# One queue and two engines in the per-source sums of a graph network's last layer

## The diff under test

All 128 partitions of a group's rows are loaded by one issue on SyncE's queue, so each buffer's semaphore counts one landing and not two. ScalarE's block is removed. VectorE does the subtraction, with the operands so arranged that the result is the same, for the group two ahead; in each of its steps it comes first, then the addition of the previous group's sums, then the one-hot of the group two ahead. Before, the one-hot came ahead of the addition.

```diff
@@ flow_sums, block.sync
                     sp.wait_ge(S["sums"], k.back4)
-                    sp.dma_start(row[0:64, k.h4, :, :].rearrange("p j c -> p (j c)"),
-                                 rows[k.span(1), 0:64].rearrange("a p f -> (a p) f")).then_inc(in_[k.h4], 16)
+                    sp.dma_start(row[0:P, k.h4, :, :].rearrange("p j c -> p (j c)"),
+                                 rows[k.span(1), 0:P].rearrange("a p f -> (a p) f")).then_inc(in_[k.h4], 16)
@@ block.tensor
-                    pe.wait_ge(in_[k.h4], k.landed(2))
+                    pe.wait_ge(in_[k.h4], k.landed(1))
@@ block.scalar
-            @block.scalar
-            def _(act):
-                act.sem_inc(S["rel"], CREDIT)
-
-                def load(k):
-                    act.wait_ge(S["sums"], k.back4)
-                    act.dma_start(row[64:P, k.h4, :, :].rearrange("p j c -> p (j c)"),
-                                  rows[k.span(1), 64:P].rearrange("a p f -> (a p) f")).then_inc(in_[k.h4], 16)
-
-                def relative(k):
-                    act.wait_ge(in_[k.h4], k.landed(2))
-
-                    act.wait_ge(S["hot"], k.back4)
-                    nc.scalar.activation(rel[:, k.h4, :], row[:, k.h4, :, H], ACT.Identity,
-                                         bias=a.baseB[:, k.span(1)], scale=-1.0).then_inc(S["rel"], 1)
-
-                def step(at):
-                    if at(0):
-                        relative(at(0))
-                    if at(3):
-                        load(at(3))
-
-                passes(act, step, ahead=3)
@@ block.vector
-                for n in ("hot", "added"):
+                for n in ("rel", "hot", "added"):
                     dve.sem_inc(S[n], CREDIT)
+
+                def relative(k):
+                    dve.wait_ge(in_[k.h4], k.landed(1))
+
+                    dve.wait_ge(S["hot"], k.back4)
+                    nc.vector.tensor_scalar(rel[:, k.h4, :], row[:, k.h4, :, H], a.baseB[:, k.span(1)], -1.0,
+                                            ALU.subtract, ALU.mult).then_inc(S["rel"], 1)
@@ block.vector, step
                         begin = dve.value_load(win[0:1, at(-1).span(1)], min_val=0, max_val=NP - AWIN)
                     if at(2):
-                        one_hots(at(2))
+                        relative(at(2))
                     if at(-1):
                         add_sums(at(-1), begin)
+                    if at(2):
+                        one_hots(at(2))
```

## The computation

```python
def direction(mask, w1, b1, g1, be1, w2, b2, g2, be2):
    attn = _masked_softmax(logits, mask[:, None])
    h = attn * flow_in
    h = _block(h, w1, b1, g1, be1)
    h = _block(h, w2, b2, g2, be2)
    h = jnp.where(mask[:, None], h, 0.0)
    return jax.ops.segment_sum(h, row, num_segments=n)
flow_d2t = direction(row < col, ...)
flow_t2d = direction(row > col, ...)
flow_total = jnp.concatenate([flow_t2d, flow_d2t], axis=1)
```

## Baseline

| | before |
|---|---|
| time, median of 3 | 7320.57 us (7316.58 to 7324.79) |
| the profiled execution's own time | 7343.05 us |
| its span in the trace | 7341.3 us |
| the stage of the 204 groups, first to last matmul | 6390.1 to 7268.3 us |
| busy in the whole span: PE / DVE / ACT / POOL | 73% / 68% / 30% / 45% |

### Profiler output for the unedited kernel

One profiled execution on the slowest core, in us unless ns is written; L12 is line 12 of the kernel. 1 busy time (PEld: TensorE's weight loads), 2 busy tenths in 40 slices (PEclk: granted clock), 3 DMA queues, 4 the chain that ended last, 5 costly groups with the idle time before them and its releaser, 6 DMA issues. The chain is left out here.

```text
span 7341.3 us, 151131 instructions
## 1 busy us (share of the span) xinstructions
PE 5346.7 (73%) x39221; PEld 4522.2 (62%) x39221; DVE 4976.8 (68%) x18021; ACT 2182.0 (30%) x5581; POOL 3299.3 (45%) x3304
## 2 busy tenths in 40 slices
PE   4998998355555667877774594999999999744443
PEld 2777777244444436666662354999999989644443
DVE  4888887555555437777775686999999999722223
ACT  1000000100000010000000593877787777500000
POOL 1777775277777407777760001444444444300000
PEclk7999999665556658999997557999999999855555
DMA  1333333122222202222231233444444444322221
GB/s 54 88 83 87 86 88 65 27 62 62 63 63 63 38 11 62 64 66 66 66 60 39 80 88 74 125 125 125 124 125 125 125 125 124 89 62 62 62 61 49
DMA packets 405001, 571.18 MB, mean 78 GB/s; under 512 B 110481, under 2 KB 246218, under 8 KB 404830
## 3 DMA queue, kind: packets, MB, share of 16 engines
q1 hardware_dynamic: 244766, 287.21, 14.8%
q0 software_dynamic: 143872, 255.90, 13.8%
q10 hardware_dynamic: 16320, 27.59, 1.1%
HBM read 497.49 MB, written 72.78 MB: 78 GB/s over the span
## 5 line engine op out<-in xcount | busy, mean ns | idle before, releaser
L557 POOL DMA_INDIRECT e_rows<-table_dram,e_idx x1632 | 1598.3, 979 | 567.9 <-issue 507.3
L1995 POOL DMA_INDIRECT message_rows_dram<-x_row,x_pidx x816 | 837.1, 1026 | 1059.8 <-ACT x_row L2082 859.4
L770 POOL DMA_INDIRECT e_rows<-table_dram,e_idx x816 | 819.1, 1004 | 248.5 <-issue 246.0
L2045 PE MATMUL bank<-x_w,x_hid 128*128 128x128 f32 x6528 | 832.1, 276 | 5.8 <-ACT x_hid L2090 5.8
L2045 PEld LDWEIGHTS bank<-x_w,x_hid 128*128 128x128 f32 x6528 | 811.6, 192 | 24.9 <-ACT x_hid L2090 6.3
L813 PE MATMUL bank<-e_rows,e_hot 128*128 128x160 f32 x1632 | 456.4, 453 | 488.9 <-DMA e_rows<-table_dram,e_idx 242.6
L627 PE MATMUL bank<-e_hot,e_prod_v 128*96 128x96 f32 x4896 | 798.1, 273 | 0.0
L622 PE MATMUL bank<-e_hot,e_prod_s 128*128 128x128 f32 x3264 | 729.4, 307 | 69.0 <-DVE l_acc_x L690 44.7
L2327 PE MATMUL bank<-a_hot,a_row 128*128 128x128 f32 x1632 | 417.2, 437 | 484.4 <-DVE a_acc L2386 461.2
L577 ACT ACTIVATE e_hid<-bank 128x256 f32<-128x256 f32 x408 | 156.4, 383 | 1960.9 <-PE bank L600 1951.4
L669 DVE TENSOR_TENSOR e_prod_s<-bank,e_rows 128x128 f32<-128x128 f32 x1632 | 460.0, 282 | 377.2 <-DMA e_rows<-table_dram,e_idx 376.4
(11 more groups left out here) (400 smaller groups left out, 10635.7 us busy)
## 6 DMA issues: line engine op xcount, KB each, us to landing
x_ea<-in_attr64T SPq DMA_DIRECT2D x408, 128.0 KB
x_scaled<-attn_rows_dram SPq DMA_DIRECT2D x408, 128.0 KB
e_rows<-table_dram,e_idx POOLq DMA_INDIRECT x2448, 2.6
a_row<-message_rows_dram ACTq DMA_DIRECT2D x204, 132.0 KB, 3.0
a_row<-message_rows_dram SPq DMA_DIRECT2D x204, 132.0 KB, 2.6
e_attr<-in_attr64T SPq DMA_DIRECT2D x408, 64.0 KB
g_wide<-low_rows_dram SPq DMA_DIRECT2D x204, 128.0 KB, 3.0
x_attn_wide<-attn_rows_dram SPq DMA_DIRECT2D x408, 64.0 KB
```

The costliest lines, as they stand in the source:

```text
L557: nc.gpsimd.indirect_dma_start(rows[:, k.h4, j, :], None, t.table, bass.IndirectOffsetOnAxis(ap=idx[:, k.h4, j:j + 1], axis=0)).then_inc(r ...
L770: nc.gpsimd.indirect_dma_start(rows[:, k.h4, j, :], None, t.table, bass.IndirectOffsetOnAxis(ap=idx[:, k.h4, j:j + 1], axis=0)).then_inc(r ...
L1995: nc.gpsimd.indirect_dma_start(a.rows, bass.IndirectOffsetOnAxis(ap=pidx[:, k.h2, j:j + 1], axis=0), row[:, k.h2, j, :], None).then_inc(se ...
L2045: nc.tensor.matmul(o[:, s * O:(s + 1) * O], hid[:, s, c, e], w2[:, s, c, :], start=(j % 2 == 0 and s == 0 and c == 0), stop=False, skip_gr ...
```

## Measured

The kernel now needs 7.3% less time.

The kernel after takes 6782.68 us (median of 4 runs, 6778.51 to 6800.36) against 7321.91 us before in the same comparison: a ratio of 0.9269, 95% interval 0.9252 to 0.9286, or about 535 us less.

What follows compares the result with a forecast made beforehand. The row buffers' three-group ring was to bind: 0.18 + 3.3 + 0.30 + 0.28 + 0.14 + 2.04 = 6.2 us. Taking 2.05 us a group, 204 x (4.30 - 2.05) = 459 us less gave 6860 us, range 6780 to 6950.

Steps and rivals of the forecast that it cites:

- A serial ring through ScalarE: In the old stage, issue, subtraction, one-hot and addition follow the matmuls serially, leaving TensorE idle 2.33 us; 4.30 us a group.
- makes one-hots two groups ahead: On VectorE, the change was said to make one-hots two groups ahead, helping cut the ring; no separate size given.
- the ring of the four row buffers: After the change, sums of k, load k+4, subtraction, addition of k+1, matmuls of k+3 span three groups: 2.1 us each.
- That ring takes 6.2 us, and a group 2.05: Row-buffer turn: 0.18 + 3.3 + 0.30 + 0.28 + 0.14 + 2.04 = 6.2 us; 2.05 us a group taken, giving 6860 us.
- The term for the matmuls: TensorE's part of the row-buffer turn, put at 2.04 us.
- the way from its issue to the subtraction: Load part of the row-buffer turn, put at 3.3 us: the half load's 3.0, a little more for double size.
- The case of the full clock: If TensorE, nearly always busy, is granted the full clock, about 1.65 us a group gives 6780 us.
- VectorE stays below the bound: VectorE's work per group was put at about 1.3 us plus its scalar load of the window; waits at 2.5 give 6950.
- The strongest way to the other side: One queue carries the double load in twice 3.0 us without overlap: 6.0 us a group, about 7670 us; slower overall 0.02.

## Looking back

### Why the direction was right and the size too small

The main cause of the 535 us is the order in ScalarE's instruction stream. There a subtraction stood behind a load that waited for the sums of the group two earlier, so TensorE, ScalarE and VectorE took turns instead of working side by side. With nothing changed but the subtraction taken one group earlier, so that the load ahead of it waited for the sums of the group three earlier, the old kernel took 6892.96 us against 7326.32 in its comparison, a ratio of 0.9408 where the whole change has 0.9269, which is 81% of the gain. TensorE's clock, which rose from a granted 0.50 to 0.98 in the stage as the idle time shrank, is part of how the gain came about: extra matmuls that filled the idle time of the old kernel raised it to 1.00 and brought 31% of the gain by themselves (7158.80 us), 3.43 us a group, while the real change reached 1.67. The two shares overlap, since the reordered old kernel also had its clock rise, to 0.80, so they aren't to be added.

Point by point:

- *A serial ring through ScalarE sets the pace: after a group's matmuls come ScalarE's issue and subtraction, VectorE's one-hot and addition, and the next matmuls, one behind the other.* Right, and shown by the reordering above. That the new kernel makes one-hots two groups ahead was put down to the change, though: VectorE's old step asked for the same group, and only the late subtraction held it back (687.8 us of VectorE's waiting between 6400 and 7260 us).
- *After the change the ring of the four row buffers binds: a load waits until its buffer is free, and from there over the subtraction and the addition to TensorE's next start a turn covers three groups.* Right as a mechanism. In the trace after, the turn through load, subtraction, addition and matmul is 5.07 us or 1.69 a group, and the stage runs at 1.67. Putting the one-hot back between subtraction and addition cost 37 us by the ratios, as it should where the addition lies on that ring.
- *That ring takes 6.2 us, and a group 2.05.* This is the step that failed. The term for the matmuls, 2.04 us, was the duration at the low clock; with the full clock granted the matmuls took 1.13, which is 0.91 of the 1.17 us by which the ring was overestimated. The remaining 0.26 us lie almost all in the load: 3.3 us had been put for the way from its issue to the subtraction, and in this turn it took 3.06, of which the landing is 2.7 in the median. The case of the full clock was named, at 1.65 us a group and 6780 us, and 6783 is what came, but it was put at the edge of the range and not at its centre. Its 1.65 was not worked out either: with 1.13 us for the matmuls the prediction's own sum gives 5.33 us or 1.78 a group, about 6806 us, so that 6780 came this close is in part luck.
- *VectorE stays below the bound, unless its scalar load of the window adds much.* Right: 225.8 of 341 us busy, and where hardly any wait for a landing was left its steps followed each other at 1.48 us, with 0.32 us idle ahead of the subtraction, where the program has that scalar load. About half of the stage's steps came at this pace, so this next bound lies only 0.2 us below the ring's 1.69.
- *The strongest way to the other side, a single queue that carries the double load in twice the time without overlap.* It did not happen: 264 KB landed in 2.7 us while the next loads were already issued. Splitting the new kernel's loads over two queues again gave 6815 us, no faster than one queue. The Trainium skill, "SBUF — State Buffer", section "The DMA setup-cost knee", has a load take about 2 us and its bytes at 436 GB/s on top; by that page an estimate for 264 KB is 2.6 us, and this trace agrees with 2.7. The Trainium skill, "Trainium Kernel Development and Optimization", section "Key Constraints", states that issuing from several engines saves only issue time, since all DMAs share the same engines; the runs agree, as the split loads brought nothing (6815.46 us against 6782.68).

Three things stay open. Whether one issue is better than two by itself: the ratios 0.9269 (0.9252 to 0.9286) with one and 0.9302 (0.9284 to 0.9321) with two touch, and the 18.6 us by which the stage was longer with two are from one trace of each. Whether the subtraction is worth anything on VectorE as such: with it left on ScalarE, and loads on SyncE's queue alone, the kernel had a ratio of 0.9337 (0.9314 to 0.9360), and with it on VectorE but the old order of one-hot and addition 0.9320 (0.9302 to 0.9338), which overlap. And what VectorE's order alone would have given in the old kernel: there the addition that TensorE waited for stood behind the one-hot, so that order was a link of the same ring. No run changed this link alone in the old kernel, so the runs show that a change of ScalarE's order was enough to break the ring, and not that it was the only way.

### What to carry to other kernels

An engine that both computes and issues loads makes every operation behind a waiting load wait too, and no engine looks busy: here one operation taken one group earlier gave 433 of 535 us. When a change closes TensorE's idle time, its matmul term belongs into the sum at both granted clocks: 2.04 us a group at 0.50 and 1.13 at full clock made most of what the prediction missed here. Once a ring through several engines binds, order each engine's step so that what frees a buffer comes ahead of work that is needed only later (37 us here).

### What the runs showed of the hardware that had not been expected

One issue of 128 partitions kept SyncE's queue for less time than one of 64: 333 against 469 ns, for twice the bytes. The two rows are from the trace of the kernel after and from that of the same kernel with its loads split (count, duration of one in ns as least/median/most, first and last start).

```profile
L2312 SPq DMA_DIRECT2D a_row<-message_rows_dram x204: 332/333/390, 6380.0 to 6720.2; - x102
```

```profile
L2312 SPq DMA_DIRECT2D a_row<-message_rows_dram x204: 468/469/548, 6360.2 to 6718.8; - x102
```

The half loads of the two queues are issued at the same moment (both at 6902.16 us in the kernel before), but that is not needed for the longer time. In the kernel before, ScalarE's queue carries nothing but its half loads, and loads of two earlier stages on SyncE's queue, the first into 64 partitions and the second into 128 (128 KB each), show a difference of the same kind, though the second reads one row for all partitions:

```profile
L1968 SPq DMA_DIRECT2D x_ea<-in_attr64T x408: 471/491/527, 4484.0 to 6322.8; - x136
L1561 SPq DMA_DIRECT2D g_wide<-low_rows_dram x204: 356/360/381, 4105.5 to 4395.5; - x102
```

The runs do not show the reason.

TensorE's granted clock was 0.50 throughout the old loop, with TensorE busy 47% of the time and idle for 2.2 to 2.6 us in each group, and 0.98 in the new one, with 70% and idle spells up to 0.9 us once the loop ran. Between them lie the reordered old kernel with 0.80 (69%, spells up to 1.6 us), the old kernel with all loads on SyncE with 0.91 (67%, up to 1.7 us), and the new kernel with the one-hot ahead of the addition with 0.97 (64%, up to 1.6 us). Such a value is a mean over stretches at both levels: in the reordered kernel the 8 matmul records from 6582.37 us took 1.13 us, and the 6 from 6584.69 us took 1.62. Neither the busy share nor the longest idle spell puts these five loops in the order of their clocks.
